# Down products one tile behind gate and up instead of two, in a fused two-layer FFN kernel

**Trace summary.** How to read it: one execution, slowest core, us unless ns; L and a number is a source line. 1 busy time by engine, 2 the same in 40 slices (tenths; PEclk the granted TensorE clock), 3 DMA queues, 4 the chain that set the end, 5 groups by cost and what they waited for, 6 DMA issues and landing times.

```text
span 696.5 us, 8884 instructions
## 1 busy us (share of the span) xinstructions
PE 680.1 (98%) x3229; PEld 557.3 (80%) x3236; DVE 378.4 (54%) x492; ACT 202.1 (29%) x311; POOL 23.8 (3%) x36
## 2 busy tenths in 40 slices
PE   7999999999999999999999999999999999999993
PEld 4888888788887888778887888878888788887792
DVE  4886717736186352755348362672617635285448
ACT  4653412134121231214221242222412133221230
POOL 2100001000010000000010000100001000010010
PEclk9999999999999999999999999999999999999997
DMA  7782200202003010031000310011100300003001
GB/s 252 253 287 60 70 1 1 97 25 70 0 0 120 27 41 0 0 120 64 4 0 15 105 66 2 0 60 61 68 0 0 120 0 2 1 0 121 2 1 61
DMA packets 21467, 37.91 MB, mean 54 GB/s; under 512 B 6690, under 2 KB 7730, under 8 KB 21186
## 3 DMA queue, kind: packets, MB, share of 16 engines
q1 hardware_dynamic: 20882, 36.64, 15.3%
q10 hardware_dynamic: 464, 0.85, 0.4%
q0 software_dynamic: 96, 0.05, 0.0%
HBM read 29.15 MB, written 8.39 MB: 54 GB/s over the span
## 4 chain that ended last, share of the span: by engine, by line
PE 93%; DVE 4%; SPq 1%; issue 1%; DMA 0%; ACT 0%; POOL 0%; DVEq 0%; POOLq 0%
PE bank L389 45%; PE acc L389 23%; PE bank L440 5%; PE bank L439 5%; PE bank L438 5%; PE bank L355 4%; PE bank L470 3%; DVE per_token L793 1%; DVE per_token L801 1%; DVE h L809 0%; PE bank L614 0%; DVE y_lo L743 0%; DVE h L811 0%; DVE xc L945 0%; DVE q L814 0%
## 5 line engine op out<-in xcount | busy, mean ns | idle before, releaser
L389 PE MATMUL bank<-y_hi,ffn 128*128 128x512 f32 x696 | 272.5, 391 | 1.3 <-POOL flags L968 1.2
L389 PE MATMUL bank<-y_lo,ffn 128*128 128x512 f32 x696 | 270.9, 389 | 0.0
L389 PEld LDWEIGHTS bank<-y_hi,ffn 128*128 128x128 f32 x696 | 130.7, 188 | 30.1 <-issue 2.4
L389 PEld LDWEIGHTS bank<-y_lo,ffn 128*128 128x128 f32 x696 | 130.7, 188 | 27.0
L389 PE MATMUL acc<-hid_hi,ffn 128*128 128x512 f32 x348 | 136.0, 391 | 0.0
L389 PE MATMUL acc<-hid_lo,ffn 128*128 128x512 f32 x348 | 135.4, 389 | 0.0
L752 DVE SCALAR_TENSOR_TENSOR hid<-bank,vecs,gated 128x512 f32<-128x512 f32 x88 | 65.2, 741 | 96.2 <-PE bank L389 96.1
L665 ACT ACTIVATE hid_hi<-hid 128x512 fp32r<-128x512 f32 x88 | 55.6, 632 | 184.6 <-DVE hid L752 181.6
L656 ACT ACTIVATE gated<-bank,vecs 128x512 f32<-128x512 f32 x88 | 60.5, 688 | 132.9 <-PE bank L389 132.9
L758 DVE TENSOR_TENSOR hid_lo<-hid,hid_hi 128x512 fp32r<-128x512 f32 x88 | 60.9, 692 | 65.7 <-ACT hid_hi L665 65.7
L793 DVE TENSOR_REDUCE per_token<-h 128x512 f32<-128x2048 f32 (+2 forms) x10 | 31.0, 3097 | 88.4 <-ACT h L669 88.4
(11 more groups left out here) (126 smaller groups left out, 564.4 us busy)
## 6 DMA issues: line engine op xcount, KB each, us to landing
xc<-x_cols SPq DMA_DIRECT2D x32, 256.0 KB, 3.7
xr<-x_rows SPq DMA_DIRECT2D x7, 1024.0 KB, 5.2
out<-xc SPq DMA_DIRECT2D x28, 256.0 KB, 2.1
xc<-ffn_w SPq DMA_DIRECT2D x4, 768.0 KB, 4.3
w_stage<-ffn_w SPq DMA_DIRECT2D x3, 768.0 KB, 5.7
h<-ffn_w SPq DMA_DIRECT2D x3, 768.0 KB, 4.7
xr<-x_rows SPq DMA_DIRECT2D x4, 256.0 KB, 3.3
per_token<-qw_t SPq DMA_DIRECT2D x1, 1024.0 KB, 7.6
```

The lines of the kernel that those rows point to most:

```text
L389: mm = pe.matmul(psum, lhs[k][exact], part if exact else part.bitcast(F32), start=first and k == 0 and part is hi[k], stop=last and k == n ...
```

**Timings so far.**

| what | value |
|---|---|
| time, median of 3 runs | 699.44 us (699.34 to 699.48) |
| the profiled execution | 698.7 us, span 696.5 us |
| PE busy | 680.1 us (98%), 3229 matmuls |
| PE weight loads busy | 557.3 us (80%) |
| DVE busy (VectorE) | 378.4 us (54%) |
| ACT busy (ScalarE) | 202.1 us (29%) |
| chain that ended last | PE 93%, DVE 4%, SPq 1%, issue 1% |
| granted TensorE clock, mean | 0.994 |

**Computes.**

```python
def layer0(x, idx, weights, gate_w, up_w, down_w, gate_s, up_s, down_s):
    y = einsum('bct,bcd->bdt', x, weights[idx])      # mix: one 64x64 matrix per batch
    g = einsum('th,ih->ti', y, gate_w) * gate_s      # 512 -> 1408, ternary weights
    u = einsum('th,ih->ti', y, up_w) * up_s
    hdn = silu(g) * u
    return einsum('ti,hi->th', hdn, down_w) * down_s # 1408 -> 512

x = x + layer0(x, ...)
x = x + layer1(x, ...)   # adapter (W plus a rank-16 delta per batch), then a quantised 512x512 FFN
```

**Modification.** Down products of tile i are issued after the up products of tile i + 1 in place of i + 2; in the first tiles of a chunk, one more tile's down products stand ahead of the layer-1 work. At the end of a chunk, one tile of down products (8 matmuls) in place of two (16) stands between the mix of the next chunk and its first gate, and in the last chunk one full tile of down products fewer stands between the last up and the last tile's down products. `hid_hi` and `hid_lo` go from three buffers to two. The number of instructions that compute is the same.

```diff
-    LAG = 2
+    LAG = 1
     H_AT, FFN_AT = 3, 7
```

**Predicted.** The prediction took TensorE to bound the kernel; nothing removed and 0 to 0.1 us added at each of seven boundaries, about 0.3 us in all, gave 699.7 us, no measurable change, with a range from 698.9 to 701.1.

**After the run.** Slower: a run takes 0.68% more time than it did.

| what | before | after |
|---|---|---|
| time, median | 699.31 us (698.72 to 699.48, 6 runs) | 703.73 us (702.67 to 706.50, 6 runs) |
| ratio after / before | | 1.0068, 95% interval 1.0057 to 1.0079 |
| profiled execution, span | 698.7 us, 696.5 us | 703.7 us, 701.5 us |
| PE busy | 680.1 us | 683.0 us |

A forecast was written before the change was run, and what follows sets the result against it.

The forecast's parts named there:

- TensorE as the bound: Where the change acts, TensorE is busy 86.93 of 87.00 us in a steady stretch, so almost no wait to remove.
- no wait inside a chunk: Inside a chunk no new wait: down of a tile still comes a whole tile of products after its up.
- the danger at the data at the chunk boundary: Chunk boundary, seven times: next gate could start at 158.95, last y_lo ends at 158.60, so it fits by some 0.35 us.
- second narrow fit: After a chunk's gate starts: first hid_lo ends about 7.06 us later, its down products at 7.2; fits by 0.1 to 0.2 us.
- 0 to 0.1 us added at each of seven boundaries: At the chunk boundaries: nothing removed and this much added at each, about 0.3 us in all.
- The way to slower: One narrow fit fails by about 0.25 us each time, a semaphore's way eating the margin: some 1.8 us, 701.2 us; slower 0.18.
- the last chunk's end fits: Last chunk's end: slot opens at 153.51, hid_lo ends at 154.12, four hid_hi products go first, about 0.9 us.

**Why the prediction was wrong.**

The prediction said 699.7 us and no measurable change; the kernel took 703.73 us, 0.7% more than before.

The main cause: TensorE's sequencer, which takes up the engine's instructions ahead of the matmuls, needs 3.3 to 3.8 us for the first jump from the end of a chunk's code over the unused arm for inexact weights, and the matmuls that are queued when it begins must last until the sequencer has the next product, 4.03 us at the end of chunk 1. At the chunk boundaries the jump begins with 17 matmuls still to start. Before the change these were 16 long down products and one short mix product, 3.85 us of work; after it they are 8 down and 9 mix products, 2.92 us. With that arm left out, the kernel one tile behind took 699.74 us in place of 703.73, and the kernel before, two tiles behind, 698.18 in place of 699.07. That edit takes away the jump, its fetch and the branch's test together, so it doesn't part these from each other; the records of the branch, 3.3 us at first and 0.18 later, say which of them is long.

Point by point:

- The prediction named TensorE as the bound and expected no wait inside a chunk. This held: a stretch of 87 us was busy 87.00 us after the change.
- It put the danger at the data at the chunk boundary, where the mixed input is split into `y_hi` and `y_lo` for the next gate: the last `y_lo` would be ready 0.35 us ahead of the gate. This held where the jump is quick: at the end of chunk 2 `y_lo` ended at 246.19 and the gate started at 246.50.
- Its second narrow fit, `hid_lo` of tile 0 at 7.06 us after the gate's start against a slot at 7.2, was true of the loop's passes: at the end of chunk 2 `hid_lo` ended 6.87 us after it (253.37 - 246.50). It failed at the start of chunk 1, where VectorE makes the adapter mask first: with the unused arm left out `hid_lo` ended 8.54 us after the gate's start there, and TensorE waited 1.19 us. In the changed kernel that wait is not seen, since the late gate covers it.
- The step that failed is the sum of what is added: "0 to 0.1 us added at each of seven boundaries", about 0.3 us, and nothing at the end of the last chunk. What the profile shows is 2.14 us at the first two boundaries, nothing at the other five, and 2.74 us at the end of the last chunk. The sum counted semaphores only and took the gate's earliest start from the products in the queue. The boundary that it read, at the end of chunk 1, was one with a slow jump: there the kernel before took 3.91 us from the first down product to the gate, but at the end of chunk 2 it took 3.72 (240.55 to 244.27). From the jump's begin to the gate it was 4.03 us before (156.877 to 160.91) and 4.03 us after (159.085 to 163.12): the gate was set by the sequencer in both. Before, the cover fell short by less than 0.2 us. After, TensorE stood idle for 0.95 us at that boundary and for 1.19 us at the end of chunk 0.
- The way to slower that it named, a semaphore's way to TensorE that eats the margin seven times, was not the one. At the five boundaries with a quick jump no margin was eaten: the gate started 5.40 us after the first mix product in place of 7.21, earlier by 8 products and no less (8 x 0.225 = 1.8).
- It said that the last chunk's end fits, from `hid_lo` alone. `hid_lo` did fit: its four products followed those with `hid_hi` at once, at 658.22. But the jump begins only when `hid_lo` of the last tile is there: that ended at 653.78 before and 657.83 after, and the jump began 0.06 us later in both, with 13 matmuls still to start before and 5 after. The adapter's first input was ready 4.0 us after the jump's begin before (657.82) and 2.2 us after (660.07), because one tile of down products no longer lies between. So the jump, and not the data, now set the first adapter product, which started 0.17 us after the jump's end. The gap ahead of it grew from 0.92 to 2.04 us, 1.12 us more, and the granted clock fell behind it, which cost 1.62 us more.

The measured terms, the two boundary gaps, the longer gap in the last chunk and the slow clock, sum up: 1.19 + 0.95 + 1.12 + 1.62 = 4.9 us, against 5.0 us between the two profiled spans (701.5 - 696.5).

The kernel one tile behind took 703.73 us with two pairs of `hid` buffers and 703.62 with three, so the smaller number of buffers is without effect. The Trainium skill, Runtime: NRT & Kernel Launch, section Instruction fetch mechanics, states that a taken branch whose target lies outside the fetched window must wait for a DMA fetch of the target page. The trace agrees as to the slow jumps: each has one 16 KB instruction fetch in its time. The quick jump at 243.6 leads over the same code and has no fetch, so on the loop's later passes the target did not have to be fetched again. In the slow jump at 159.085 the packet was under way for 0.88 us (159.96 to 160.84) of 3.25, and packets of the same size and queue at 117.45 and 146.22 went by without a gap on TensorE. What fills the rest of the jump stays open.

**What to carry to other kernels.**

Products that seem to be mere backlog at the end of a loop body or of an `If` arm can be the cover for the sequencer's jump, and it is their time that counts, not their number (17 in both kernels here); before shortening that backlog, compare the first pass with later ones, as a gap that appears only in the first pass can come from the code and not from the data, as it did here. A boundary to be used for an estimate should be a pass in which no such jump hides, and the estimate needs the sequencer's own time (here 4.03 us from the begin of one slow jump to the next product) beside the semaphores. A gap of 2 us just ahead of a dense stretch can also cost the clock, here 1.6 us, more than the gap itself added.

**What the runs showed of the hardware that was not expected.**

- The same jump takes 3.25 to 3.8 us on the first pass and 0.17 to 0.19 us on the later ones, in all four kernels that have it.
- The sequencer reached that jump with exactly 17 matmuls still to start at every chunk boundary of these four kernels, whether these were mix products, 0.109 us apart, or down products, 0.225 us apart.
- An uncovered slow jump goes with an uncertain time: the three kernels that have one spread over 2.2 to 3.8 us between runs (702.34 to 704.57, 702.67 to 706.50, 699.85 to 703.42), the two without these jumps over 0.15 and 0.47 us. How much of the spread is the jump and how much the clock behind it was not parted.
- The clock's fall is not a matter of the gap's length alone: after 2.04 and 2.44 us it fell in two profiles, after 2.47 us it stayed at 1.00 in a third. The same stretch of products behind the gap then took 7.08, 7.06 and 5.46 us. The Trainium skill, TensorE: Matmul & The Clock Gate, section What's actually happening, gives 1.2 and 2.4 GHz as the two levels. The trace agrees: the products at L614 started 0.21 us apart while the clock was low and 0.11 us apart after.
